# Output products of the last attention as three float16 products

**Trace summary.** The page is one execution under the profiler, slowest core; times in us unless marked ns, Lnnn a source line. Parts: engine busy times, 40 slices in busy tenths (PEclk is TensorE's granted clock), DMA queues, the critical chain, the costliest instruction groups (busy, mean ns, idle before and its releaser), DMA issues.

```text
span 527.1 us, 8631 instructions
## 1 busy us (share of the span) xinstructions
PE 489.9 (93%) x3404; PEld 182.7 (35%) x3404; DVE 360.0 (68%) x585; ACT 329.5 (63%) x438; POOL 179.6 (34%) x180
## 2 busy tenths in 40 slices
PE   6989989999999879999999879999999999999986
PEld 4444433243334222222223333433333433332333
DVE  6688988148638889999514287777878778773341
ACT  2428778573144378888967565777676777674154
POOL 5005544430000000000202227655666755767010
PEclk9889999999999999999999999999999999999999
DMA  6341218000002121000000000000000000000001
GB/s 192 100 118 45 65 27 228 1 0 0 1 0 60 50 61 53 19 11 26 2 15 1 0 15 1 16 2 16 15 1 17 1 16 1 1 1 0 1 0 40
DMA packets 20825, 16.11 MB, mean 31 GB/s; under 512 B 2305, under 2 KB 19890, under 8 KB 20786
## 3 DMA queue, kind: packets, MB, share of 16 engines
q1 hardware_dynamic: 19298, 13.87, 9.5%
q10 hardware_dynamic: 1488, 1.70, 1.0%
HBM read 10.85 MB, written 4.72 MB: 30 GB/s over the span
## 4 chain that ended last, share of the span: by engine, by line
PE 74%; DVE 14%; ACT 5%; DMA 3%; SPq 2%; issue 1%; POOL 0%; DVEq 0%; ACTq 0%
PE ps L1695 11%; DVE neg_max L1085 9%; PE ps L1676 8%; PE ps L907 7%; PE ps L858 4%; PE ps L614 4%; PE ps L1602 4%; PE ps L1643 3%; PE ps L892 3%; PE ps L1770 3%; PE ps L510 3%; PE ps L1684 3%; PE ps L1365 2%; PE ps L1350 2%; PE ps L506 2%; PE ps L484 2%
## 5 line engine op out<-in xcount | busy, mean ns | idle before, releaser
L1085 DVE TENSOR_REDUCE neg_max<-ps 128x1 bf16<-128x512 f32 (+3 forms) x256 | 134.5, 586 | 15.1 <-PE ps L858 6.8
L1142 ACT ACTIVATE big<-ps 128x1024 f32<-128x1024 f32 (+1 forms) x112 | 105.9, 967 | 23.5 <-PE ps L892 23.3
L1868 DVE TENSOR_REDUCE neg_max<-ps 128x2 bf16<-128x1024 f32 x64 | 78.5, 1230 | 25.2 <-PE ps L1643 25.2
L1800 ACT ACTIVATE big<-ps 128x1024 f32<-128x1024 f32 x64 | 63.7, 1021 | 24.6 <-PE ps L1684 24.3
L1908 POOL TENSOR_TENSOR hid<-hid,big 128x1024 f32<-128x1024 f32 x32 | 75.3, 2354 | 6.3 <-ACT big L1800 1.6
L1695 PE MATMUL ps<-big,w_ada 128*64 128x512 f32 x256 | 64.9, 606 | 0.0
L1908 POOL TENSOR_TENSOR hid<-big 128x1024 f32<-128x1024 f32 x16 | 41.9, 2619 | 59.4 <-ACT big L1800 59.4
L907 PE MATMUL ps<-big,v_pad 128*32 128x256 f32 (+3 forms) x704 | 61.2, 428 | 0.4
L1212 POOL COPY v_pad<-v_all 128x128 f32<-128x128 f32 x16 | 5.1, 321 | 150.9 <-PE ps L907 88.9
L858 PE MATMUL ps<-k_pad,q_st 64*128 64x512 f16 (+3 forms) x256 | 43.6, 346 | 8.4 <-DVE neg_max L1085 4.3
L892 PE MATMUL ps<-q_exp,k_pad 64*128 64x512 f16 (+3 forms) x256 | 41.3, 339 | 4.3 <-DVE k_lo L756 1.1
(11 more groups left out here) (235 smaller groups left out, 821.8 us busy)
## 6 DMA issues: line engine op xcount, KB each, us to landing
k_pad<-stacked SPq DMA_DIRECT2D x56, 32.0 KB, 1.8
w_pair<-in_L_cond_W_qkv SPq DMA_DIRECT2D x8, 192.0 KB, 2.8
stacked<-hid SPq DMA_DIRECT2D x8, 128.0 KB, 2.4
stacked<-q_hi SPq DMA_DIRECT2D x8, 128.0 KB, 2.3
stacked<-k_hi SPq DMA_DIRECT2D x8, 128.0 KB, 2.4
q_st<-stacked SPq DMA_DIRECT2D x2, 384.0 KB, 3.4
w_up<-in_L_cond_W SPq DMA_DIRECT2D x3, 256.0 KB, 4.4
w_down<-in_L_cond_W SPq DMA_DIRECT2D x3, 256.0 KB, 5.1
```

What stands on the lines that cost most here:

```text
L1085: nc.vector.tensor_reduce(neg_max[:, i % 2, t, at:at + 1], ps[:, self.max_bank(m, h), self.max_place(ts, t)], AX_X, ALU.max, negate=True). ...
L1142: nc.scalar.activation(probs[:, i % 2, e:GH:2, at:at + n], ps[:, bank:bank + 2, 0:n], ACT.Exp, scale=self.scale).then_inc(self.exp_done.se ...
L1800: nc.scalar.activation(probs3[:, u % 2, :, k, :], ps[:, bank:bank + 2, :], ACT.Exp, scale=DW ** -0.5).then_inc(exp3_done, 1)
L1868: nc.vector.tensor_reduce(neg_max3[:, u % 2, t, :, 0], ps[:, bank:bank + 2, :], AX_X, ALU.max, negate=True).then_inc(max3_taken, 1)
```

**Old kernel.**

| | us |
|---|---|
| time, median of 3 runs | 529.65 (526.71 to 531.89) |
| profiled execution, its time | 528.8 |
| profiled execution, its span | 527.1 |
| TensorE busy | 489.9 (93%) |
| VectorE busy | 360.0 (68%) |
| ScalarE busy | 329.5 (63%) |
| GpSimd busy | 179.6 (34%) |

**Computes.**

```
def _attention(x, W_qkv, W_out, b_out):      # x: 2 x 512 x 128, HEADS 16, DH 64, INNER 1024
    qkv = x @ W_qkv
    q, k, v = jnp.split(qkv, 3, axis=-1)     # each reshaped to (B, T, HEADS, DH)
    attn = jnp.einsum('bqhd,bkhd->bhqk', q, k) * DH ** (-0.5)
    attn = jax.nn.softmax(attn, axis=-1)
    out = jnp.einsum('bhqk,bkhd->bqhd', attn, v).reshape(B, T, INNER)
    return out @ W_out + b_out
x = x + g_msa * _attention(_modulate(_layernorm(x), sh_msa, sc_msa), W_qkv, W_out, b_out)
x = x + g_mlp * _ff(_modulate(_layernorm(x), sh_mlp, sc_mlp), W1, b1, W2, b2)
```

**Patch.** The divided output of a unit goes to a two-slot float32 buffer (`sq`) instead of a slot of its own. ScalarE rounds it to float16 (high part), two bodies after the unit's own; GpSimd subtracts the high from the float32 value (low part) behind the sums of that body; VectorE does so for the last two units. W_out is multiplied by 256 and split into high and low parts on VectorE, ahead of the second MLP's residuals, and the gate is divided by 256. `pe3_join` makes three float16 products instead of one float32 product. In the tail, the denominators of the last unit and one more join move ahead of the layer norm's products.

```diff
+        gate3 = sb("gate3", [P, NB])
...
-        pair_out = big[:, 1, :, :].rearrange("p g (u t) -> p (g u) t", t=T)
+        pair_parts = big[:, 1, :, :].rearrange("p g n -> p (g n)").bitcast(F16).rearrange("p (i u t) -> p i u t", i=2, t=T)
+        pair_hi, pair_lo = pair_parts[:, 0, :, :], pair_parts[:, 1, :, :]
+        wo_parts = w_op1.rearrange("p c n -> p (c n)").bitcast(F16).rearrange("p (i c n) -> p i c n", i=2, n=D)
+        wo_hi, wo_lo = wo_parts[:, 0, :, :], wo_parts[:, 1, :, :]
+        pair_out = sq
...
         def pe3_join(pe, b, c):
 
-            pe.wait_ge(pair3_out, NB * c + b + 1)
-            last = nc.tensor.matmul(ps[:, b, :], w_o3[:, c, :], pair_out[:, NB * c + b, :], start=(c == 0), stop=(c == NC - 1))
+            u = NB * c + b
+            pe.wait_ge(wo_split, 3)
+            pe.wait_ge(pair_hi_ready, u + 1)
+            for n, w in enumerate((wo_hi, wo_lo)):
+                nc.tensor.matmul(ps[:, b, :], w[:, c, :], pair_hi[:, u, :], start=(c == 0 and n == 0), stop=False)
+            pe.wait_ge(pair_lo_ready, u + 1)
+            last = nc.tensor.matmul(ps[:, b, :], wo_hi[:, c, :], pair_lo[:, u, :], start=False, stop=(c == NC - 1))
             if c == NC - 1:
                 last.then_inc(out3_ps, 1)
...
+        def act3_pair_hi(act, u):
+            act.wait_ge(pair3_out, u + 1)
+            nc.scalar.copy(pair_hi[:, u, :], pair_out[:, u % 2, :]).then_inc(pair_hi_ready, 1)
...
                 act3_inverse(act, u - 1)
+            if u >= 2:
+                act3_pair_hi(act, u - 2)
             if u + 2 < UNITS:
                 act3_split(act, u + 2, 1)
...
         def dve3_divide(dve, u):
...
-            nc.vector.tensor_tensor(out=pair_out[:, u, :], in0=ps[:, 2, :], in1=inv3, op=ALU.mult).then_inc(pair3_out, 1)
+            if u >= 2:
+                dve.wait_ge(pair_lo_ready, u - 1)
+            nc.vector.tensor_tensor(out=pair_out[:, u % 2, :], in0=ps[:, 2, :], in1=inv3, op=ALU.mult).then_inc(pair3_out, 1)
+
+        def pool3_pair_lo(pool, u):
+            pool.wait_ge(pair_hi_ready, u + 1)
+            nc.gpsimd.tensor_tensor(out=pair_lo[:, u, :], in0=pair_out[:, u % 2, :], in1=pair_hi[:, u, :],
+                                    op=ALU.subtract).then_inc(pair_lo_ready, 1)
...
+        def dve3_out_weights(dve):
+            nc.vector.tensor_scalar(wo_hi, w_o3[:, :, :], WSC, None, ALU.mult).then_inc(wo_split, 1)
+            nc.vector.tensor_scalar(gate3[:, :], mods[:, 14, :], 1.0 / WSC, None, ALU.mult).then_inc(wo_split, 1)
+            dve.wait_ge(wo_split, 1)
+            nc.vector.scalar_tensor_tensor(out=wo_lo, in0=w_o3[:, :, :], scalar=WSC, in1=wo_hi,
+                                           op0=ALU.mult, op1=ALU.subtract).then_inc(wo_split, 1)
...
             for u in range(UNITS):
                 pool3_sums(pool, u)
+                if u >= 2:
+                    pool3_pair_lo(pool, u - 2)
...
             pe3_outputs(pe, UNITS - 1, 3)
+            pe3_denominators(pe, UNITS - 1)
             pe3_join(pe, 0, NC - 1)
             for c in range(3):
                 pe3_join(pe, 1, c)
             norm3b.centre(pe, 0, stream3)
-            pe3_denominators(pe, UNITS - 1)
-            pe3_join(pe, 1, 3)
-            pe3_join(pe, 1, 4)
+            for c in range(3, 6):
+                pe3_join(pe, 1, c)
             norm3b.variance(pe, 0)
-            for c in range(5, NC):
+            for c in range(6, NC):
                 pe3_join(pe, 1, c)
             mlp3.norm_up(pe, stream3)
...
             act3_sum_hi(act, UNITS - 1)
+            act3_pair_hi(act, UNITS - 2)
             act3_log(act, UNITS - 1)
             act3_inverse(act, UNITS - 1)
+            act3_pair_hi(act, UNITS - 1)
             norm3b.act_skewed(act)
...
-                nc.vector.scalar_tensor_tensor(out=xT[:, b, :], in0=ps[:, b, :], scalar=mods[:, 14, b:b + 1],
+                dve.wait_ge(wo_split, 3)
+                nc.vector.scalar_tensor_tensor(out=xT[:, b, :], in0=ps[:, b, :], scalar=gate3[:, b:b + 1],
                                                in1=xb[:, b, :], op0=ALU.mult, op1=ALU.add).then_inc(stream3, 1)
...
             dve3_sum_lo(dve, UNITS - 1)
+            dve3_pair_lo(dve, UNITS - 2)
             join(0)
             dve3_divide(dve, UNITS - 1)
+            dve3_pair_lo(dve, UNITS - 1)
             norm3b.apply_hi(dve, 0, mlp3.split_count(0))
             join(1)
...
                 mlp2.dve_norm(dve)
+                dve3_out_weights(dve)
                 mlp2.dve(dve)
```

More of the change, by code:

```diff
@@ L1561, in build_program @@
         den3_log, den3_inv, pair3_out = sem("den3_log"), sem("den3_inv"), sem("pair3_out")
+        pair_hi_ready, pair_lo_ready = sem("pair_hi_ready"), sem("pair_lo_ready")
+        wo_split = sem("wo_split")
         probs3 = big[:, 0, :, :].rearrange("p (s h) (k t) -> p s h k t", s=2, t=T)
@@ L1878, in dve3_divide, with dve3_pair_lo @@
             dve.wait_ge(pv3_ps, u + 1)
-            nc.vector.tensor_tensor(out=pair_out[:, u, :], in0=ps[:, 2, :], in1=inv3, op=ALU.mult).then_inc(pair3_out, 1)
+            if u >= 2:
[5 more added lines that the diff above has]
+                                    op=ALU.subtract).then_inc(pair_lo_ready, 1)
+        def dve3_pair_lo(dve, u):
+            dve.wait_ge(pair_hi_ready, u + 1)
+            nc.vector.tensor_tensor(out=pair_lo[:, u, :], in0=pair_out[:, u % 2, :], in1=pair_hi[:, u, :],
+                                    op=ALU.subtract).then_inc(pair_lo_ready, 1)
+        def dve3_out_weights(dve):
[4 more added lines that the diff above has]
+                                           op0=ALU.mult, op1=ALU.subtract).then_inc(wo_split, 1)
         def dve3_body(dve, u):
```

**Predicted.** TensorE was taken to bound the tail: sixteen joins go from about 15.3 to 10.4 us, 4.9 less, part given back behind the variance, leaving the second residual about 3.5 us earlier. Predicted 526.2 us, range 522.5 to 530.5.

**Effect.** Faster: a run takes 0.6% less time than it did.

The changed kernel takes 525.24 us (median of 20 runs, 522.69 to 528.74) against 528.05 us for the kernel before (20 runs, 526.66 to 532.28). The ratio is 0.994, with a 95% interval of 0.9919 to 0.9962: 2.0 to 4.3 us faster. The profiled execution has a span of 524.4 us, before 527.1.

What follows compares the result with a forecast made beforehand.

Steps and rivals of the forecast that it cites:

- 3.5 us less: Tail of the last attention: VectorE starts the second residual about 3.5 us earlier, and what follows is as before.
- The join's price: TensorE in the tail: float32 join 1.05 us between output products, 0.86 to 0.91 in a row; three float16 products 0.65.
- 12.7 us become 9.1: Joins ahead of item 0's variance product: 14 instead of 13, yet the variance ends 3.6 us earlier.
- What is given back: Behind the variance: two joins cover 1.3 us, but VectorE reaches the second residual only after the same 2.7 us.
- the early denominators would block: Denominators moved forward on TensorE: claimed not to block, low sums ready about 491 us, TensorE there about 492 us.
- The side work: Rounding (ScalarE, 0.6 us a unit) and low part (GpSimd, 1.25 us) fall into idle time; weight passes run beside second MLP.
- strongest way to the other side: Rounding delays each unit's key split, projections and maxima: 14 x 0.6 = 8.4 us against 3.5 won, 534.5 us; over 1% slower 0.11.

**Why the prediction was right.**

The prediction was 526.2 us in a range of 522.5 to 530.5; measured were 525.24 us against 528.05 for the kernel before. It forecast 3.5 us less; the medians are 2.8 us apart (2.0 to 4.3), and the traces show 3.25 us less, all of it between the start of the joins (the 16 products with W_out, `pe3_join`) and the second residual, the stretch called the tail. That the time itself was met within 1 us is in part luck: the forecast started from a median of three runs, 529.65 us, 1.6 us above that of 20, and the gain forecast too large took some of that back.

The main cause: the joins stand in the tail, where TensorE holds the chain. As one float32 product they took 15.34 us in all, the first 13 of them, ahead of the norm's variance product, 12.75 us; as three float16 products the 14 now ahead of it take 9.82 us. That the joins ahead of the variance product count one for one, and the two behind it do not, was shown by taking one of the three products out of every join: the tail became 2.97 us shorter, which is 14 products of 0.21 us and not 16 (3.4 us).

- *The join's price.* The prediction took 0.65 us for a join everywhere, from three float16 products in a row. Behind output products or denominators, with weights of 64 columns, it took 0.76 us, and 7 of the 14 joins ahead of the variance stand so. The same shows in float32: the 3.63 us for four joins that it read as 0.91 each are one of 1.05 behind output products and three of 0.86. The term "12.7 us become 9.1", 3.6 us won, was mis-sized: 12.75 became 9.82, 2.9 us. Two small gains that it had not counted, 0.12 us at the denominators (moved behind the output products of the same width) and 0.18 us at the variance product, brought the variance's end to 3.23 us earlier.
- *What is given back.* The prediction said that the layer norm's logarithm and exponential on ScalarE and the high part of its output (the float16 rounding) on VectorE, 2.7 us behind the variance, would set the second residual, and no longer the last joins. It was so: 2.6 us lay between the variance's end (500.30 us) and the residual (502.89 us), and the last join was through about 1.3 us before it. With three joins behind the variance instead of two the residual came 0.64 us earlier, though TensorE did the same work.
- *The order of the tail.* The prediction asked only whether the early denominators would block, and they did not (their low sums were ready at 491.65 us, TensorE reached them at 493.33). What it did not see is that the order is needed. With the old order and float16 joins only 1.58 us were won, as the last unit's rounding came late and ScalarE's square of the norm stood behind it; the new order with float32 joins cost 0.34 us. Together they gave 3.25. Only half of the new order helps: with float16 joins, moving the denominators forward and nothing else made the tail 2.31 us shorter (26.46 to 24.15 us), and the further join ahead of the variance product made it 0.64 us longer again, so the changed kernel leaves that much unused.
- *The side work.* Predicted as free, and it was. The rounding took 0.60 us and the low part 1.17 us (1.25 estimated). Put into the kernel before alone, they and the weight split gave a ratio of 1.0001 (0.9965 to 1.0036) and left the 212.7 us from late in the third layer's attention to the tail as they were to 0.02 us. The prediction's strongest way to the other side, 8.4 us of delayed splits, did not come, since ScalarE's waits ahead of the splits, 1.5 us each, shrank to 1.1 us and none vanished.

The Trainium skill, FP8 and Floating Point Precision, section "TensorE Precision Notes", states that a true float32 product is four passes through the array. The rows agree: 0.86 us for one float32 product in a row against 0.215 us for one in float16, and three float16 products in a row took 0.65 us, three quarters.

**What to carry to other kernels.**

Price a shortened product by its neighbours as well: behind products whose weights have 64 columns a join, whose weights have 128, cost 0.11 us more than in a row. Then look at what the freed engine waits for next. Here a chain through ScalarE and VectorE took over behind the last norm product, and only the joins ahead of that product paid. Work that is added to another engine can be free in the steady part and still bind at the end, where it stands in program order ahead of the operation that the chain needs; move what releases it forward with it.

**What was not expected of the hardware.**

*The first 44 us decide most of where an execution lies.* All seven traces need 212.67 to 212.70 us from late in the third layer's attention to the tail, but they reach that attention's end between 264.85 and 268.46 us, the same code. Most of that difference is older: a group of products in the first layer's attention starts at 43.85 us in the kernel before, at 44.70 in the changed kernel and between 46.61 and 47.65 in the other five, and from there to the third layer's they need 220.1 to 221.0 us. Early on the same products run at two speeds. The chain of waits of the kernel before has for the first variance product:

```profile
10.28 0.98 PE ps L510 x2
```

and that of the kernel with the side work alone:

```profile
11.58 1.92 PE ps L515 x2
```

Two traces have the short form, those of the kernel before and of the changed kernel (0.96 us), and five the long one. The granted clock of the stretch from 10 to 20 us is 0.83 and 0.66 in those two and 1.00 in the five, so that row does not tell it; the durations do. Why was not tested. So a span compared with a span can be off by more than this change's whole effect.

*A product behind weights of another width takes longer.* In the changed kernel the first two products of a join take 0.54 us behind 64 columns and 0.43 behind 128, be those in float32 (the centring) or float16 (a join), and also behind the float16 denominators it is 0.54. So it goes with the width and not with the number format. No run changed the width alone, and why it is so stays open.

*VectorE stalls beside GpSimd.* The split of the last MLP's weights, in the changed kernel:

```profile
485.90 0.69 DVE L1899 TENSOR_TENSOR sq<-ps,hid 128x512 f32<-128x512 f32 x1 [5.23 <-PE ps L1702]
...
486.51 2.44 DVE L590 TENSOR_SCALAR k_pad<-w_up 128x512 f16<-128x512 f32 x1
...
488.63 1.34 POOL L1903 TENSOR_TENSOR big<-sq,big 128x512 f16<-128x512 f32 x1
...
488.99 1.53 DVE L592 SCALAR_TENSOR_TENSOR k_pad<-w_up,k_pad 128x512 f16<-128x512 f32 x1
```

The first pass (L590) takes 0.43 us in the median of its three places and 2.44 us here, ending 0.3 us after GpSimd's sum; before it took 2.42 us here. The second (L592) took 0.69 us before and 1.53 us now, beside the new subtraction of GpSimd, which itself took 1.34 instead of 1.16 us. The division (L1899), with one input in PSUM, took its usual 0.69 us though GpSimd was at a sum as well. The Trainium skill, SBUF — State Buffer, section "SBUF: two separate sides", says that the two engines share a pair of ports which one holds for a whole instruction while the other blocks, and that VectorE asks for it in its two-port modes or with two inputs in SBUF; these rows agree with that. No run here takes GpSimd's work away by itself. The last low sums started at 490.44 us, though their input from ScalarE was ready at 489.76, and nothing waited for them.
